# ScalarE's order in a two-layer recurrent kernel: the FFN gate's SiLU placed ahead of layer 1's exponential

## The diff under test

In each piece s >= 1 of g = 1, 2, 3, ScalarE's `silu(g, s - 1)` moves from between the second exponential and the tanh to ahead of the first exponential. Nothing is added or removed. The instructions of the other engines are the same.

```diff
                 for s in range(DC):
                     k = (g - 1) * DC + s
+                    if g < G and s >= 1:
+                        silu(g, s - 1, 4 + (s - 1) % 2)
                     e.activation(L["z"][:], L["z"][:], Act.Exp, bias=bdt[:, s:s + 1])._wait_ge(s_z, k + 1).then_inc(s_ez, 1)
                     if g == 1 and s < DC - 1:
                         for b in range(2):
...
                     if g == 1 and s < DC - 1:
                         for b in range(2, 4):
                             tern(32 + 4 * (s + 1) + b)
-                    if g < G and s >= 1:
-                        silu(g, s - 1, 4 + (s - 1) % 2)
                     e.activation(cbuf[k % 2][:], cbuf[k % 2][:], Act.Tanh)._wait_ge(s_cc, k + 1).then_inc(s_tanh, 1)
                     if k:
                         e.wait_ge(s_y, k)
```

## What the kernel has to compute

```python
# layer 0
xn = layernorm(x)
s  = wkv_recurrence(xn)                       # 64 states, linear scan, output projection
g  = silu(gelu(xn @ tern(W1).T + b1) @ tern(W2).T + b2)
x  = x + s * g
# layer 1
xn = layernorm(x); xq = int8_round(xn)
dt = clip(softplus(xq @ Wdt.T + b_dt), 0.001, 1.0)
b_t, c_t = clip(xq @ Wx.T + b_x, -5, 5)       # two halves
alpha = exp(clip(dt * A, -10, 0))             # A = -softplus(A_log)
h  = cumprod(alpha) * cumsum(dt * b_t / shifted_cumprod(alpha))
y  = h * tanh(c_t)
x  = x + y * silu(xn @ tern(Wf).T)
```

## Baseline

| | before |
|---|---|
| time, median of 3 runs | 1097.65 us (1096.82 to 1098.31) |
| profiled execution: own time | 1094.83 us |
| profiled execution: span of the slowest core | 1093.3 us (cores 1080.3 to 1093.3) |
| TensorE matmul busy | 822.3 us, 75% |
| VectorE busy | 694.6 us, 64% |
| ScalarE busy | 653.4 us, 60% |
| granted TensorE clock of the cores | 0.918 to 0.925 |

### Profiler output for the unedited kernel

The page is one execution under the profiler, slowest core; times in us unless marked ns, Lnnn a source line. Parts: engine busy times, 40 slices in busy tenths (PEclk is TensorE's granted clock), DMA queues, the critical chain, the costliest instruction groups (busy, mean ns, idle before and its releaser), DMA issues.

```text
span 1093.3 us, 11858 instructions; the slowest of 8 cores (1080.3 to 1093.3 us)
## 1 busy us (share of the span) xinstructions
PE 822.3 (75%) x3907; PEld 384.4 (35%) x3978; DVE 694.6 (64%) x1160; ACT 653.4 (60%) x831; POOL 117.7 (11%) x134
## 2 busy tenths in 40 slices
PE   2356567789778678778799999999999998358660
PEld 1242222334334333323345444434544443233220
DVE  5647677734556446767753268885326888629994
ACT  5748896767558555565458545545854554455661
POOL 0029710000200000100110001111000111000000
PEclk9999999999889888889999999999999999559985
DMA  8991168698567544444330002223000222100211
GB/s 251 344 345 59 43 164 292 215 309 286 158 217 220 172 147 95 135 145 126 81 112 1 1 10 49 48 58 68 1 1 10 49 49 58 38 1 10 27 22 19
DMA packets 32907, 121.32 MB, mean 111 GB/s; under 512 B 4496, under 2 KB 4752, under 8 KB 31568
## 3 DMA queue, kind: packets, MB, share of 16 engines
q1 hardware_dynamic: 22832, 93.30, 26.7%
q0 software_dynamic: 10016, 27.27, 12.1%
HBM read 102.73 MB, written 17.83 MB: 110 GB/s over the span
## 4 chain that ended last, share of the span: by engine, by line
PE 33%; issue 24%; DVE 16%; ACT 13%; DMA 9%; SPq 2%; POOL 2%; DVEq 0%; ACTq 0%; POOLq 0%
PE ps L366 13%; PE ps L330 10%; PE ps L427 5%; DMA stage<-w2p 5%; DMA stage<-l1p 3%; DMA w1f<-w1p 2%; ACT hq L839 2%; DVE l_c L622 2%; ACT L860 2%; DVE l1q L587 2%; SPq L235 1%; DVE l_c L657 1%; DVE absc L591 1%; PE ps L340 1%; ACT x1n L899 1%
## 5 line engine op out<-in xcount | busy, mean ns | idle before, releaser
L366 PE MATMUL ps<-xslot,l1q 128*128 128x512 bf16 x1006 | 246.8, 405 | 45.3 <-ACT l_gt L968 23.1
L330 PE MATMUL ps<-xslot,w1q 128*128 128x512 bf16 x994 | 240.9, 392 | 26.5 <-DVE w1q L581 19.3
L340 PE MATMUL ps<-hq,w2q 128*128 128x512 bf16 x750 | 168.2, 379 | 0.8
L366 PEld LDWEIGHTS ps<-xslot,l1q 128*128 128x128 fp8e4 x1024 | 103.2, 103 | 183.8 <-issue 82.3
L330 PEld LDWEIGHTS ps<-xslot,w1q 128*128 128x128 fp8e4 x1024 | 98.7, 100 | 146.8 <-issue 51.1
L839 ACT ACTIVATE hq<-ps,vp 128x512 bf16<-128x512 f32 x128 | 87.5, 693 | 80.1 <-PE ps L330 79.8
L340 PEld LDWEIGHTS ps<-hq,w2q 128*128 128x128 fp8e4 x768 | 75.1, 98 | 90.7
L1002 POOL DMA_DIRECT2D outT<-l_c x32 | 28.2, 881 | 637.3 <-DVE l_c L661 637.3
L591 DVE TENSOR_REDUCE absc<-stage 128x1 f32<-128x1024 f32 x56 | 67.7, 1213 | 42.0 <-DMA stage<-l1p 27.5
L959 ACT ACTIVATE l_al<-l_al 128x512 f32<-128x512 f32 x32 | 20.2, 630 | 122.5 <-DVE l_al L629 122.5
L833 ACT ACTIVATE stage<-stage,scl 128x1024 int32<-128x1024 f32 x64 | 72.0, 1142 | 29.5 <-DMA stage<-w2p 17.7
(11 more groups left out here) (163 smaller groups left out, 1277.6 us busy)
## 6 DMA issues: line engine op xcount, KB each, us to landing
stage<-w2p SPq DMA_DIRECT2D x64, 512.0 KB, 5.9
stage<-l1p SPq DMA_DIRECT2D x64, 512.0 KB, 4.6
w1f<-w1p SPq DMA_DIRECT2D x8, 2048.0 KB, 39.9
outT<-l_c POOLq DMA_DIRECT2D x33, 256.0 KB, 4.8
xtile<-x SPq DMA_DIRECT2D x16, 512.0 KB, 15.8
xring<-xT POOLq DMA_DIRECT2D x27, 256.0 KB, 4.3
outT<-xring POOLq DMA_DIRECT2D x27, 256.0 KB, 3.1
xnspill<-xslot POOLq DMA_DIRECT2D x1, 1024.0 KB, 5.5
```

Source lines behind the costliest of these rows:

```text
L330: m = e.matmul(bank(b), w1q[p][:, c * 128:(c + 1) * 128], X[g][:, c, :], start=(c == 0), stop=(c == DC - 1))
L340: m = e.matmul(bank(b), w2q[j][:, c * 128:(c + 1) * 128], hq[j][:], start=(j == 0), stop=(j == J - 1))
L366: m = e.matmul(bank(w), l1q[4 * c + w][:, d * 128:(d + 1) * 128], src[:, d, :], start=(d == 0), stop=(d == DC - 1))
```

## Expected

The prediction took a loop through TensorE, VectorE and ScalarE to set the period in g = 2 and 3, with TensorE nearly full. 1097.65 - 7.3 (3.7 us a pass, two passes) = 1090.3 us, range 1087.0 to 1094.5.

## Timing with the edit

The edit saved 1.2% of the run time.

The kernel took 1082.52 us (median of 4 runs, 1081.83 to 1087.8) against 1097.24 us (median of 4 runs of the kernel before): ratio 0.9877, 95% interval 0.9843 to 0.9911. The two medians lie 14.7 us apart; the ratio amounts to 13.5 us. Timed a second time, the same pair gave a ratio of 0.9918 (0.9891 to 0.9945), which is 9.0 us (7.4 by the medians); the experiments look at which part of this belongs to the change. Runs in which the cores of one die ran at a visibly lower clock are left out of every comparison.

The account below looks back on a forecast made before the run.

Parts of the forecast that it names:

- The sum in the passes: TensorE's waits before projections in g = 2 and 3: six of 0.61 us removed, 3.7 us a pass, 7.3 us for both.
- the gap at the pass's end: Seventh projection gap of the g = 2 pass: not counted, because the following projection waits for the unmoved last SiLU.
- VectorE can follow: VectorE idles 0.98 + 0.45 = 1.43 us a piece waiting for TensorE, more than the 0.62 us taken out.
- The later exponential costs nothing: First exponential about 0.69 us later; of 2.2 us slack before VectorE's clamp about 0.9 remains, no new wait.
- the rival by which the clamp would be held: Delayed first exponential holds VectorE's clamp in all 21 pieces, 14.5 us against 7.3 gained: about 1105 us; slower given 0.04.
- Nothing in the first pass (g = 1): In g = 1, layer-1 products behind the projection still wait 0.98 us for VectorE's ternary weights; gain counted as 0.
- The 1 us held possible in early pieces: In g = 1, perhaps 1 us gained in early pieces, beside the counted 0.

## Looking back

### Why the prediction had the cause right and the size wrong

**What made the kernel faster.** In the second and third of the passes of eight pieces (g = 2 and 3), ahead of all but the last of the projection matmuls, TensorE waited about 0.62 us for ScalarE's SiLU of the FFN gate, though the SiLU's input was complete long before. In a piece of the kernel before, the FFN-out that feeds it had ended ahead of the projection at 691.81 us, and the SiLU started at 705.78, the four layer-1 products and a further FFN-out later (the prediction named only the former):

```profile
691.81 0.37 PE L348 MATMUL ps<-states,owb 64*128 64x512 bf16 x1 [0.61 <-ACT sgate L860]
...
703.84 0.63 ACT L959 ACTIVATE l_al<-l_al 128x512 f32<-128x512 f32 x1 [4.05 <-DVE l_al L629]
...
704.49 1.28 ACT L860 ACT_TABLE_LOAD   x1
...
705.78 0.69 ACT L860 ACTIVATE sgate<-ps,vp 128x512 f32<-128x512 f32 x1
```

The SiLU stood in ScalarE's order behind an exponential (L959) that waits for VectorE's chain. Moved ahead of the first exponential, it is done ten microseconds before it is needed. A piece now takes 14.24 us instead of 14.91, and each of the two passes 103.9 us instead of 107.7. Letting TensorE run the projection behind the layer-1 products, with ScalarE's order untouched, shortened the pass at least as much (103.5 us) and the kernel by 8.6 us: the wait is the cause.

The Trainium skill, in "TensorE: Matmul & The Clock Gate", section "Architectural detail: the array is 16× 32×32, not 1× 128×128", says that ScalarE's and VectorE's queues are strictly first in, first out. The trace agrees: the SiLU started at 705.78 us, right behind the exponential and its table load, with its input long done.

**The sum in the passes: right.** Six gaps of 0.61 us a pass were forecast, 3.7 us, and 3.8 were measured. That the gap at the pass's end would not count was right: the last projection waits for a SiLU that was not moved, and its wait grew from 3.1 to 3.8 us.

**VectorE can follow: right.** It had 1.43 us of waits for TensorE a piece and was to lose 0.62. In the piece looked at after the change it still waits 0.55 and 0.45 us, so TensorE is what binds.

**The later exponential costs nothing: right.** About 0.9 us of slack between the first exponential and VectorE's clamp was forecast, 0.97 measured; the rival by which the clamp would be held, 1105 us, did not come about.

**Nothing in the first pass (g = 1): right.** There the wait moved one instruction on, to the ternary weights from VectorE (4.87 us instead of 0.98). With the move made in g = 1 alone the ratio was 0.9995 (0.9976 to 1.0014). The 1 us held possible in early pieces is not seen either: the pass took 141.1 us on the quickest core before and after.

**A term that was missing.** The prediction put the last round, layer 1 alone, at no change. It begins 1.3 us sooner: from the last of VectorE's scans of h in the pass ahead to the first in this round it was 62.9 us on every core before and 61.5 to 61.7 after. The instructions are the same; TensorE's granted clock rises earlier in the round's first products. Core 6 before, then after, in stretches that begin two microseconds after the first matmul of these products (columns: length; busy us and count of TensorE, weight load, VectorE, ScalarE and GpSimd; granted clock, DMA share, GB/s):

```profile
980.00:985.00 5.00, 5.00 (x17) 1.96 (x16) 1.71 (x3) 0.72 (x1) 0.00 (x0) 0.68 0.00 0
985.00:990.00 5.00, 5.00 (x25) 2.23 (x23) 3.67 (x8) 2.05 (x3) 0.00 (x0) 1.00 0.00 0
```

```profile
957.50:962.50 5.00, 5.00 (x24) 2.19 (x22) 2.54 (x4) 0.72 (x1) 0.00 (x0) 0.95 0.00 0
962.50:967.50 5.00, 5.00 (x24) 2.25 (x23) 4.13 (x8) 3.32 (x5) 0.00 (x0) 1.00 0.00 0
```

On core 6 before, the granted clock was 0.50, the level of 1.2 GHz, until between 5 and 6 us after the first matmul; after the change, until between 2 and 3 us. A matmul started every 0.43 us at this level and every 0.22 us at 2.4 GHz. With the move in g = 2 and 3 alone this stretch was short too (61.6 to 61.7 us), with the move in g = 1 alone it was not (62.9 to 63.0), and with the projection moved on TensorE it was 61.9 to 62.9 by core. The change brings it about on most cores, but it is not a saving to count on: in the second profile of the whole change two cores had 63.0 and 63.1, and in the second profile of the kernel before one core had 61.5; the clock rose between 5 and 6 us after the first matmul on the core with 63.1, and between 2 and 3 us on the one with 61.5. Why the clock rises earlier is open; no run tried it.

**Where the prediction failed: the time it started from, and the width of its range.** The forecast was 1090.3 us, with a range from 1087.0 to 1094.5; 1082.5 was measured. The sum subtracted 7.3 us from 1097.65 us, the median of three runs of the kernel before that lay 1.5 us apart, and took that for the kernel's time and spread. It is neither. The 48 runs of the unchanged kernel that are compared here went from 1089.2 to 1098.3 us, with an average of 1094.3: the start was 3.4 us too high. The second fault is the 1.3 us of the last round, put at nothing. From 1094.3 the trace's 7.6 + 1.3 = 8.9 us lead to 1085.4, below the range; the nine runs of the whole change average 1085.1.

The rest of the first result comes from a few runs that lay far apart. In the first timing the runs before lay at the upper end (1095.8 to 1098.3), and three of the four runs after at the lower end of theirs (1081.8 to 1089.0 in all); the second timing gave 9.0 us, and the move in the two effective passes alone 10.2. Whether the first four runs of before were slow by chance or by something in that session is not known. The two profiles show where their own difference lies. The slowest cores differ by 12.9 us: 7.6 in the two passes, 1.4 at the start of the last round, 2.3 because the first pass began sooner, and 3.7 because core 6 before was that much longer in the pass of g = 1, where a transfer of weights took 7.25 us instead of 4.4; the slowest core after gave back 2.1, most of it late in the last round. Cores of one execution of the unchanged kernel reached the last weight scale ahead of the first pass between 372.1 and 380.5 us, and needed 141.1 to 145.0 us for the pass of g = 1. The 5.8 us between 14.7 and 8.9 are therefore not shown to be an effect of the change, and the repeat speaks against it.

### What to carry to other kernels

Where an in-order engine serves two streams of work, put ahead the instruction whose input is complete and for which a busier engine waits; the price is what the instructions behind it have in slack, and both can be read from a timeline of one period. Check that the busier engine isn't held by something else a step later: the same move gave 3.8 us a pass in two passes and nothing in the one where weights were late. Before trusting a median of few runs to a per cent, look at how far apart the cores of one execution are before they reach the changed code, and repeat the runs of before: the forecast's starting time carries their luck too.

### What the runs showed of the hardware

No time was lost around a table load beyond the load itself: before the change the exponential ahead of it ended at 704.47 us, the load started at 704.49 and took 1.28 us, and the SiLU started at 705.78. Tanh and SiLU share a load: after the change one load (672.96 us) serves the tanh, the layer-1 gate's SiLU and the moved SiLU, which ends at 678.41. With TensorE busy on all eight cores for 14.2 to 14.4 of 15 us before the change and 14.8 to 15.0 after, the granted clock stayed at 1.00, the 2.4 GHz level, in three stretches of 15 us looked at on every core in the pass of g = 2 (660 to 705 us before, 645 to 690 after); filling TensorE's gaps cost no clock there.
